# Products of zeros on TensorE inside the waits of a graph layer and its expert stage

**Trace summary.** The page is one execution under the profiler, slowest core; times in us unless marked ns, Lnnn a source line. Parts: engine busy times, 40 slices in busy tenths (PEclk is TensorE's granted clock), DMA queues, the critical chain, the costliest instruction groups (busy, mean ns, idle before and its releaser), DMA issues.

```text
span 473.0 us, 12882 instructions
## 1 busy us (share of the span) xinstructions
PE 381.5 (81%) x4344; PEld 345.4 (73%) x4345; DVE 294.8 (62%) x704; ACT 222.5 (47%) x351; POOL 135.6 (29%) x241
## 2 busy tenths in 40 slices
PE   0895598999998789982339999999999999999300
PEld 0784488999998656762339999999999999999200
DVE  2886997999993563466954445444444444444774
ACT  2475566888886255660024444444444444443000
POOL 3050000000000400000044665665565666653300
PEclk9987589999999887975559999999999999999755
DMA  9520399999999369930012222211221221223999
GB/s 217 138 56 1 48 173 201 208 208 215 220 220 202 83 236 391 354 110 0 0 46 62 73 69 67 75 69 69 75 67 67 73 71 69 75 67 97 242 229 313
DMA packets 112696, 62.15 MB, mean 131 GB/s; under 512 B 86625, under 2 KB 106743, under 8 KB 112544
## 3 DMA queue, kind: packets, MB, share of 16 engines
q1 hardware_dynamic: 101168, 41.80, 36.4%
q0 software_dynamic: 6272, 14.93, 9.8%
q10 hardware_dynamic: 5232, 5.12, 3.5%
HBM read 27.70 MB, written 13.64 MB: 87 GB/s over the span
## 4 chain that ended last, share of the span: by engine, by line
PE 69%; DVE 10%; DMA 7%; ACT 5%; issue 4%; SPq 4%; POOL 0%; ACTq 0%; DVEq 0%; POOLq 0%
PE psum L931 20%; PE psum L942 19%; PE psum L792 8%; PE psum L783 7%; PE psum L850 3%; PE psum L920 2%; DMA w_sb<-pair_rows 2%; PE psum L872 2%; SPq L389 2%; DVE res L1147 2%; DMA b_rows<-in_L_ffn_b_dram 2%; PE psum L723 2%; PE psum L714 1%; SPq L289 1%; DMA pair_rows<-yb,scol 1%
## 5 line engine op out<-in xcount | busy, mean ns | idle before, releaser
L931 PE MATMUL psum<-xgT,w_now 128*128 128x128 f32 x832 | 103.4, 278 | 0.0
L931 PEld LDWEIGHTS psum<-xgT,w_now 128*128 128x128 f32 x832 | 99.0, 195 | 0.3 <-issue 0.3
L942 PE MATMUL psum<-w_sb,hT 128*128 x416 | 98.4, 380 | 0.0
L593 ACT CAST cts<-psum 128x1000 bf16<-128x1000 f32 x100 | 78.3, 814 | 25.5 <-PE psum L783 25.0
L942 PEld LDWEIGHTS psum<-w_sb,hT 128*128 128x128 f32 x416 | 75.1, 190 | 8.3 <-issue 0.3
L681 ACT ACTIVATE hT<-up 128x512 f32<-128x512 f32 x52 | 32.7, 630 | 99.4 <-DVE up L1365 99.4
L792 PE MATMUL psum<-z,at 125*128 (+1 forms) x1800 | 67.8, 194 | 4.4 <-DMA at<-cts 4.4
L670 ACT COPY w_now<-w_sb 128x1024 f32 x52 | 54.4, 1046 | 33.1 <-DVEq L1330 21.9
L792 PEld LDWEIGHTS psum<-z,at 125*128 125x128 bf16 x1800 | 62.4, 98 | 5.5 <-issue 3.0
L1365 DVE TENSOR_TENSOR up<-psum,b1T 128x512 f32<-128x512 f32 x52 | 35.9, 691 | 48.1 <-PE psum L931 48.1
L494 POOL DMA_INDIRECT pair_rows<-yb,scol x52 | 52.0, 1000 | 47.0 <-issue 33.7
(11 more groups left out here) (230 smaller groups left out, 354.5 us busy)
## 6 DMA issues: line engine op xcount, KB each, us to landing
w_sb<-in_L_ffn_W_dram SPq DMA_DIRECT2D x2, 4096.0 KB, 19.6
token_rows<-tok SPq DMA_DIRECT2D x5, 560.0 KB
tok<-pair_rows SPq DMA_DIRECT2D x5, 560.0 KB
w_sb<-pair_rows SPq DMA_DIRECT2D x5, 560.0 KB
out_dram<-res ACTq DMA_DIRECT2D x5, 560.0 KB
res<-in_x_dram ACTq DMA_DIRECT2D x3, 560.0 KB
res<-in_x_dram SPq DMA_DIRECT2D x2, 560.0 KB
b_sb<-in_L_ffn_b_dram SPq DMA_DIRECT2D x1, 1024.0 KB, 22.2
```

Of the source, the lines that this page charges most:

```text
L593: act.copy(cts[:, par, :, d0:d0 + nw * WD].rearrange("p h (b d) -> p b h d", b=nb), psum[:, bank:bank + nb, 0:wb * WC].rearrange("p b (d h ...
L931: last = pe.matmul(psum[:, j % 2, c * P:(c + 1) * P], w1_now[:, j % 2, k, c * P:(c + 1) * P], xgT[:, j % 2, k, :], start=(k == 0), stop=(k ...
L942: last = pe.matmul(psum[:, 4 + j % 2, 0:D], hT[:, j % 2, k, :], w2_sb[:, ds(e, 1), k, :].rearrange("p a h -> p (a h)"), start=(k == 0), st ...
```

**Timings so far.**

| | us |
|---|---|
| median of 3 runs | 482.33 |
| lowest, highest | 472.21, 484.59 |
| the profiled execution, its own time | 475.0 |
| its span in the profile | 473.0 |
| TensorE busy (81% of the span) | 381.5 |
| VectorE busy | 294.8 |
| ScalarE busy | 222.5 |

**Reference program.**

```python
# gnn: y = segment_sum(ln(x)[dst], src) + w * ln(x)
h = relu(y @ W1.T)          # 256 -> 64 (applied ahead of the sum in the kernel)
h = relu(h @ W2.T)          # 64 -> 32
h = relu(h @ W3.T)          # 32 -> 256
x = x + h + ln(x)
# ffn on xn = layernorm(ln(x)) * gamma + beta
logits = xn @ Wr + br
top_vals, top_idx = top_k(logits, 2); w = softmax(top_vals)
y_e = gelu(xn @ W1[e] + b1[e]) @ W2[e] + b2[e]
x = x + sum over the two chosen e of w_e * y_e
```

**Patch.** A helper issues n products of a row of zeros with a row of ones, in bfloat16, into columns of PSUM that nobody reads at that time. It is called at these places: ahead of the layer stage and around its first transposes (4, 2 and 3 products of 512 columns); in each of the five groups ahead of the token transposes (5 products of 184 columns); in groups 0 to 3 between the wait of each of the token tiles 2, 3 and 4 and its transpose (3 products of 184 columns each); in routing ahead of the first pair products (36 of 512 columns) and of the second ones (6); and ahead of the first expert block, before and behind its waits (8 and 12). A wait for the router's bias comes ahead of the first fillers in PSUM bank 3.

```diff
+            def filler(bank, n, c0=0, c1=512):
+
+                for _ in range(n):
+                    pe.matmul(psum[:, bank, c0:c1], ones16[0:1, :], zeros16[:, 0:c1 - c0], start=True, stop=True)
...
                     pe.wait_ge(tok_norm, i + 1)
                     if i >= len(TURN):
                         pe.wait_ge(tokT_sb, i + 1 - len(TURN))
+                    if t >= 2 and g < NG - 1:
+                        filler(3, 3, P + NT * NX, 512)
                     for k in range(KD):
                         last = pe.transpose(psum[:, TURN[i % len(TURN)], k * T:(k + 1) * T], tok[:, i, k * P:(k + 1) * P], ident[0:T, 0:T])
...
+            filler(7, 4)
             turn_y(0)
+            filler(7, 2)
             second_layer(0)
+            filler(7, 3)
             for k in range(NG + 2):
...
                 if k + 1 < NG:
                     second_layer(k + 1)
+                if k == 0:
+                    pe.wait_ge(bias_sb, 1)
+                if k < NG:
+                    filler(3, 5, P + NT * NX, 512)
                 if 0 <= k - 1 < NG:
                     turn_tokens(k - 1)
...
             pe.matmul(psum[:, 6, 0:2 * NB], ones16[0:1, :], zeros16[:, 0:2 * NB], start=True, stop=True)
+            filler(7, 36)
             for k in range(2):
+                filler(7, 6 * k)
                 pe.wait_ge(pair_oh, k + 1)
...
+            filler(7, 8)
             pe.wait_ge(L["experts"], 48)
             pe.wait_ge(slots_ready, 1)
+            filler(7, 12)
```

**Estimate beforehand.** PE was taken to bound the layer stage and expert loop, VectorE routing. Layer gain 7.7 less 2 for fillers plus 2.3 at the first expert block gave 8 us at best, off 482: 474 us, range 465 to 482.

**Outcome.** Slower: a run takes 5.8% more time than it did.

| | before | with the change |
|---|---|---|
| median, us | 478.23 (4 runs) | 500.38 (4 runs) |
| lowest, highest, us | 472.21, 484.59 | 499.11, 503.11 |
| span of the profiled execution, us | 473.0 | 501.2 |
| PE busy, us | 381.5 | 438.9 |
| mean granted clock | 0.883 | 0.864 |

The change makes the kernel slower: ratio 1.058, 95% interval 1.049 to 1.067. Executions of the kernel before scatter between 468 and 485 us (those beside the experiments included), and every ratio here compares the quicker executions of each kernel, so this one says 27 us where the medians say 22.

What follows compares the result with a forecast made beforehand.

Steps and rivals of the forecast that it cites:

- if zero products keep the clock up: Layer stage: zero fillers hold TensorE's clock up through its half-clock stretches, gaining 7.7 us at most.
- the route to slower: Clock does not rise for one-row zeros; pair products 5.5 us later, layer fillers cost 4; 491 us, chance 0.05.
- The gain of the layer stage: Layer stage: half-clock stretches shortened by 7.7 us at most, less 2 us net for fillers.
- Its three terms: Layer-stage stretches: first 7.2 us to about 4.0, second 8.4 to about 5.1, third gives 1.4.
- The price of the layer stage in the slow case: Layer stage: if the clock does not rise, its fillers cost 4 us.
- the 36 and 6 fillers push the pair products back by 5.5 us: Routing: if the clock does not rise, these fillers delay the pair products by 5.5 us.
- the fillers end before the rows come: Ahead of the first expert block: fillers end by 243 us, before the gathered rows arrive.
- 2.3 us gained if the clock survives the wait for the gathered rows: Start of the expert loop: first block with transposes takes 4.3 us at half clock against 2.0, 2.3 gained.

**Why the prediction was wrong.**

The main cause of the measured slowdown: the fillers, products of a single row put into TensorE's waits, occupied TensorE but did not raise its clock, so they were paid for and gave nothing back. A run of 36 of them kept PE busy for all of 15.50 us at a granted clock of 0.50; the same 36 with 128 rows of zeros took 9.36 us, with the clock at 1.00 for the last 4 us of them. Whether the operand was zeros or ones made no difference to that: one row of ones stayed at 0.50 (15.56 us), 128 rows of ones rose as those of zeros did (9.52 us). The kernel took 499.3 us with one row of ones (one run), against 500.4 with the change, and 479.6 (zeros, median) and 465.6 (ones, one run) with 128 rows. Going from 1 to 128 rows changes both operands of a filler together, and no number between the two was run.

Step by step:

- **The step that failed: "if zero products keep the clock up".** The forecast of 474 us hung on this condition, that the clock rises under fillers of one row, and no reason was given for it. The opposite case, in which one row does not count, was named as the route to slower; it was given 491 us and a chance of 0.05, and left out of the range of 465 to 482 us. It is the one that came: 15.50 us of fillers at 0.50. The rise that it relied on had been seen only under products of many rows, 64 to 128 in the layer stage and 128 in the expert loop, and never under a run of products with one.
- **The gain of the layer stage, 7.7 us less 2 for fillers, net 5.7.** (Its three terms, 3.2, 3.3 and 1.4, add up to 7.9.) The size was about right for a clock that rises: with 128 rows of ones the stage took 50.8 us instead of 56.4, 5.6 us less, and with 128 rows of zeros 52.5, 3.9 us less. With one row it went the other way. The same stage took 67.5 us: 9.7 us of fillers and 5.6 us more for the other work, at a mean clock of 0.71 instead of 0.79, less 4.2 us of idle time filled.
- **The price of the layer stage in the slow case, 4 us, was too small.** It was 11.1 us in the profile of the change, 7.4 us with the fillers of routing taken out, and 15.7 us with one row of ones. The prediction counted the fillers' time but not the half clock at which more of the other work then ran: the router's products took 20.0 us in all instead of 13.9, and between 184 and 192 us they and the third layer's ran at 0.50 although PE had no gap there.
- **Routing.** The estimate that the 36 and 6 fillers push the pair products back by 5.5 us at the half clock was right: VectorE waited 5.4 us for them. The 20 fillers behind them took 8.7 us, and the transposes of the first two blocks (L938) then ran at once, without a wait for gathered rows; the prediction had the fillers end before the rows come, and its route to slower counted nothing for them. In the kernel before, PE waited 6.8 us there; from the second pair products' end to the first expert product it is now 10.3 us instead of 8.4, the rest of routing's loss. From the last logits to the first expert product it is 37.8 us instead of 30.5. With the fillers of the layer stage taken out it is 37.8 us too.
- **The first expert block, 2.3 us gained if the clock survives the wait for the gathered rows.** With one row the clock had not risen ahead of that wait, so nothing was there to survive it (3.75 us for the first products, as before). With 128 rows it did in one execution (1.95 us) and not in another (3.17 us).
- **The start of the span is not the change's.** The profile after reaches the layer stage 10.1 us later. The four fillers ahead of it take 1.0 us, but only the last 0.5 us of that falls behind the end of the first piece of y, which the stage waits for anyway. The 10 us come from the first 50 us, where the instructions are the same: 20 products of the graph's first layer took 4.44 us there and 2.40 us in the profile before.

```profile
28.28 2.40 PE L723 MATMUL psum<-gW1T,xT 128*125 128x64 f32 x20
```

```profile
18.83 4.44 PE L728 MATMUL psum<-gW1T,xT 128*125 128x64 f32 x20
```

The first row is the kernel before, the second the kernel after. Two kernels that differ only in the value put into the filler's tile show the same difference, 167.9 and 157.5 us up to the layer stage, so it is scatter between executions, and 10 of the 28 us between the two profiled spans belong to it. It does not make the result: with a quick start of 158.9 us the kernel with one row of ones still had a span of 496.7 us, 15.7 us lost in the layer stage and 7.3 in routing. Which start the unprofiled executions of the change had is not known. That 128 rows would make the kernel faster than before in the median is not shown either: 479.56 against 479.81 us for zeros (the quickest 470.46 against 468.26), and one run for ones.

The Trainium skill, in "TensorE: Matmul & The Clock Gate", section "What's actually happening", says that the default state is throttled and that activity releases the throttle, and describes activity as how busy PE has been recently. The products of 128 rows agree with it (1.00 within 9.4 us). The products of one row do not: PE was busy for 15.50 of 15.50 us and the clock stayed at 0.50. The measurement decides: busy time in a profile is not by itself what the clock follows.

**What to carry to other kernels.**

Give a filler that is to raise TensorE's clock many rows: here a product of one row took PE's time and raised nothing, whatever values it carried, and zeros raised the clock as ones did once there were 128 rows; how many are enough was not measured. Read the granted clock over the fillers themselves before counting on them, and price the case in which it does not rise with the slower clock of the real work as well as with the fillers' own time. A filler holds up the work that stands behind it on its engine (VectorE waited 5.4 us for the pair products here), so place it where even at the half clock it ends before that work is needed.

**What the runs showed of the hardware that was not expected.**

TensorE's granted clock did not rise during nearly 32 us (240.7 to 272.4 us of the kernel after, 0.50 throughout) in which PE ran without a gap, with products of one row in 27 of them and the 50 pair products, of 125 rows each, in between.

The clock's column can also mislead at the start of an execution. In the first 50 us of the profile after it reads 1.00 while the durations there are those of the half clock (4.44 us against 2.40 for the same 20 products). The first change of the clock that the trace records is a rise at 47.1 us, and ahead of it the column shows the full clock:

```profile
0.00:50.00 50.00, 35.85 (x174) 32.08 (x175) 26.34 (x112) 22.00 (x62) 10.21 (x28) 1.00 0.40 97
```

The Trainium skill, in "TensorE: Matmul & The Clock Gate", section "Seeing it yourself", warns that these clock events have been seen to be unreliable. The events of this execution fit its durations (the fifth set of those 20 products, from 46.0 us, took 2.85 us); what is off is the stretch ahead of the first event, and there the durations are the better witness.
